# Queries and keys of the second and third layer: from the natural tile to the stacks by twelve SBUF to SBUF transfers a job, without the DRAM buffer

## The diff under test

For units of the second and third layer the store is gone. Behind the wait for the low part, SyncE issues twelve transfers from `natural` straight into the stack: for each of the three parts four transfers, each from 32 partitions to 32 other partitions with 2 KB a partition. Each counts on the slot's semaphore, so that a job adds 12 to it instead of 3. The first and the fourth layer keep the way through DRAM.

```diff
+                bounced = UNITS[u][0].name in (0, 3)
+                stored_before[u, job] = 16 * stores_on[slot]
+                stores_on[slot] += bounced
+                moves_on[slot] += {("K", 0): 6, ("K", 3): 12}.get((job[0], UNITS[u][0].name), 3) if bounced else 12
...
+                if name in (1, 2):
+                    stack = KS if job[0] == "K" else QS
+                    sp.wait_ge(lo_done, splits[u, job] + 1)
+                    for quad, part in enumerate((HI, LO, HI) if job[0] == "Q" else (HI, HI, LO)):
+                        for r in range(4):
+                            dst = stack[32 * quad:32 * quad + 32, par, 8 * n + 2 * r:8 * n + 2 * r + 2, :]
+                            sp.dma_start(f32(dst), f32(NAT[32 * r:32 * r + 32, slot, part, :]).rearrange("p (s n) -> p s n", n=TOK)
+                                         ).then_inc(nat_moved[slot], 16)
+                    return
                 sp.wait_ge(nat_stored[slot], stored_before[u, job] + 16)
...
-                elif op[0] == "J" and op[1:] in nat_slot:
+                elif op[0] == "J" and op[1:] in nat_slot and UNITS[op[1]][0].name in (0, 3):
                     do_store(*op[1:])
```

More of the change, by code:

```diff
@@ L302, in build @@
     nat_slot, moved_before, moved_after, stored_before = {}, {}, {}, {}
-    moves_on = [0] * NAT_SLOTS
+    moves_on, stores_on = [0] * NAT_SLOTS, [0] * NAT_SLOTS
     for n, op in enumerate(script):
@@ L337, in build @@
                 moved_before[u, job] = 16 * moves_on[slot]
-                stored_before[u, job] = 16 * (len(nat_slot) // NAT_SLOTS - (len(nat_slot) % NAT_SLOTS == 0))
-                moves_on[slot] += {("K", 0): 6, ("K", 3): 12}.get((job[0], UNITS[u][0].name), 3)
+                bounced = UNITS[u][0].name in (0, 3)
+                stored_before[u, job] = 16 * stores_on[slot]
+                stores_on[slot] += bounced
+                moves_on[slot] += {("K", 0): 6, ("K", 3): 12}.get((job[0], UNITS[u][0].name), 3) if bounced else 12
                 moved_after[u, job] = 16 * moves_on[slot]
```

## What the kernel has to compute

```python
# second layer (L1)
a = _layer_norm(audio_kv, ln_gamma, ln_beta)
Q = (hidden_states @ Wq.T).reshape(B, Tt, HEADS, HEAD_DIM).transpose(0, 2, 1, 3)
K = (a @ Wk.T).reshape(B, Ta, HEADS, HEAD_DIM).transpose(0, 2, 1, 3)
V = (a @ Wv.T).reshape(B, Ta, HEADS, HEAD_DIM).transpose(0, 2, 1, 3)
scores = jnp.einsum('bhtd,bhsd->bhts', Q, K) * scale
attn = jax.nn.softmax(jnp.where(mask, scores, -inf), axis=-1)
out = jnp.einsum('bhts,bhsd->bhtd', attn, V)
...
# third layer (L2): the same with layer_norm on the query side and biases, then
y = jax.nn.gelu(layer_norm(hidden, ln2_w, ln2_b) @ fc_w + fc_b, approximate=True)
return residual + y @ proj_w + proj_b
```

## The kernel as it stood

| what | value |
|---|---|
| time, median of 3 runs | 753.14 us |
| profiled execution, slowest core (6) | span 754.3 us |
| spans of the 8 cores | 736.0 to 754.3 us |
| PE busy | 642.1 us (85%) |
| ACT, DVE, POOL busy | 328.3, 423.3, 241.3 us |
| PE idle ahead of the scores (L585) until a transfer into `key_stack` landed | 21.0 us in 6 waits |
| chain that ended last: share of `bounce<-natural`, of `key_stack<-bounce` | 5%, 2% |
| store of a job to `bounce` (512 KB), issue to landing | 3.9 us median |
| load of a part into a stack (256 KB), issue to landing | 3.9 to 4.5 us median |
| one issue of such a load on SyncE (L1505) | 303/432/1152 ns min/median/max |

### Profiler output for the unedited kernel

One profiled execution on the slowest core, in us unless ns is written; L12 is line 12 of the kernel. 1 busy time (PEld: TensorE's weight loads), 2 busy tenths in 40 slices (PEclk: granted clock), 3 DMA queues, 4 the chain that ended last, 5 costly groups with the idle time before them and its releaser, 6 DMA issues.

```text
span 754.3 us, 11929 instructions; the slowest of 8 cores (736.0 to 754.3 us)
## 1 busy us (share of the span) xinstructions
PE 642.1 (85%) x4665; PEld 476.5 (63%) x4665; DVE 423.3 (56%) x799; ACT 328.3 (44%) x591; POOL 241.3 (32%) x213
## 2 busy tenths in 40 slices
PE   4597888798989968697887977789999969999996
PEld 3364555464657656575755755577888867777774
DVE  5866565465863363156257354755666437565754
ACT  2045347356585456327506513524342333454341
POOL 5502154124155033517602633643443210020101
PEclk9769789898999977988989987979999997999999
DMA  5707006215024621752452467115332053400000
GB/s 124 180 20 193 19 16 157 85 45 112 21 66 126 158 68 57 223 171 82 120 160 86 119 187 182 36 32 136 109 113 83 27 138 101 119 8 2 29 1 29
DMA packets 50712, 70.50 MB, mean 93 GB/s; under 512 B 6764, under 2 KB 21696, under 8 KB 50656
## 3 DMA queue, kind: packets, MB, share of 16 engines
q1 hardware_dynamic: 43504, 57.94, 29.1%
q10 hardware_dynamic: 7152, 11.80, 5.1%
HBM read 51.22 MB, written 16.25 MB: 89 GB/s over the span
## 4 chain that ended last, share of the span: by engine, by line
PE 38%; DMA 9%; DVE 5%; ACT 3%; POOL 3%; issue 1%; SPq 1%; DVEq 0%; POOLq 0%; ACTq 0%
PE jobs L290 9%; PE attended L656 6%; PE scores_t L290 5%; DMA bounce<-natural 5%; PE scores_t L621 4%; PE scores L585 4%; PE attended L290 3%; PE scores L290 3%; PE scores_t L626 3%; DMA key_stack<-bounce 2%; DMA weights_k_raw<-w_wk 2%; DMA weights_b_raw<-w_wo 1%; SPq L1505 1%; PE scores_t L605 1%; DVE x_split L1098 1%
## 5 line engine op out<-in xcount | busy, mean ns | idle before, releaser
L833 ACT ACTIVATE probs<-scores_t 128x512 f32<-128x512 f32 x256 | 148.1, 599 | 150.6 <-PE scores_t L626 149.6
L1028 DVE TENSOR_REDUCE minus_max<-scores 128x1 fp32r<-128x512 f32 (+1 forms) x192 | 125.8, 678 | 106.6 <-PE scores L585 105.6
L585 PE MATMUL scores<-key_stack,query_stack 97*128 97x256 f32 (+1 forms) x384 | 127.5, 399 | 52.5 <-DMA key_stack<-bounce 21.0
L585 PEld LDWEIGHTS scores<-key_stack,query_stack 97*128 97x128 f32 x384 | 71.9, 216 | 102.0 <-issue 41.0
L626 PE MATMUL scores_t<-query_stack,key_stack 101*128 101x256 f32 (+1 forms) x512 | 113.0, 307 | 17.8 <-ACT probs L833 17.5
L626 PEld LDWEIGHTS scores_t<-query_stack,key_stack 101*128 101x128 f32 (+1 forms) x512 | 100.1, 209 | 38.7 <-ACT probs L833 23.1
L1037 DVE RECIPROCAL reciprocals<-attended 128x128 f32<-128x128 f32 x80 | 74.3, 942 | 58.0 <-PE attended L656 58.0
L656 PE MATMUL attended<-probs,ones 128*32 128x256 f32 x1024 | 79.0, 432 | 2.9 <-DVE reciprocals L1037 2.9
L656 PE MATMUL attended<-probs,values 128*32 128x256 f32 x1024 | 74.5, 412 | 0.0
L853 ACT ACTIVATE query_stack<-scores_t 5x512 fp32r<-5x512 f32 (+2 forms) x48 | 35.1, 732 | 64.3 <-PE scores_t L605 63.2
L1018 DVE CUSTOM_DVE_ANT_0 scores<-scores,mask_clamped 128x256 f32<-128x256 f32 x128 | 51.2, 447 | 19.2 <-PE scores L585 18.6
(11 more groups left out here) (184 smaller groups left out, 980.0 us busy)
## 6 DMA issues: line engine op xcount, KB each, us to landing
bounce<-natural SPq DMA_DIRECT2D x28, 512.0 KB, 3.9
query_stack<-bounce SPq DMA_DIRECT2D x48, 256.0 KB, 4.5
key_stack<-bounce SPq DMA_DIRECT2D x24, 256.0 KB, 3.9
ff_chunk_raw<-w_fc SPq DMA_DIRECT2D x16, 256.0 KB, 2.7
ff_chunk_raw<-w_proj SPq DMA_DIRECT2D x16, 256.0 KB, 2.7
key_stack<-bounce SPq DMA_DIRECT2D x24, 128.0 KB, 4.2
ctx_raw<-ctx SPq DMA_DIRECT2D x4, 512.0 KB, 6.8
weights_b_raw<-w_wk ACTq DMA_DIRECT2D x2, 1024.0 KB, 8.3
```

What stands on the lines that cost most here:

```text
L585: last = pe.matmul(SB[:, n % 2, i * layer.keys:(i + 1) * layer.keys], stack_q(u, ROW1 + 1, qt, q0 + i * P, P), keys, start=True, stop=True)
L833: act.activation(PR[:, steps[u, s] % 2, j, :], AB[:, v % 2, :], ACT.Exp, scale=layer.scale).then_inc(act_done, 1)
L1028: dve.tensor_reduce(dst, src, AX.X, ALU.max, negate=True).then_inc(maxima_done, 1)
```

## On the chip

The edit cost 2.3% of the run time.

The changed kernel takes 772.92 us (median of 5 runs, lowest 769.80), the kernel before 753.14 us. The ratio is 1.0227, with a 95% interval of 1.0175 to 1.0280: slower by 2.3%, or about 17 us; the two medians lie 19.8 us apart. One of the five runs of the changed kernel (805.95 us), and two of the seven of the kernel before beside the experiments (799 us), had one die at a granted clock of 0.77 to 0.79, and all ratios leave them out.

What follows compares the result with a forecast made beforehand. TensorE was taken as the bound except where units 5, 6 and 7 wait for SyncE's serial work. 1.7 us won and 2.6 and 2.5 lost make 3.4 lost; with unit 4's 0 to 3, 753.1 + 4 = 757 us, range 743 to 765.

Steps and rivals of the forecast that it cites:

- the mechanism of serial issues: SyncE's queue: the store's landing (3.9 us median) goes, but twelve issues stand where four stood, 7.4 us per job.
- the sum: Whole kernel: 3.4 us lost over units 5 to 7, plus unit 4's estimate, taken as 753.1 + 4 = 757 us.
- unit 4: Second layer's first unit: twelve issues push back the gathers of the first layer's moments, 0 to 3 us, mostly hidden.
- TensorE's own busy time: TensorE: no term given; the sum holds only starts of units 5 to 7 and unit 4's delayed gathers.
- 0.59 us for an issue and 2.0 us for the landing: SyncE's new transfers: 0.59 us per issue, about 0.62 with the gap; landing adds 2.0 us.
- hardly less: SyncE, per job: twelve issues, 7.4 us, take hardly less than the DRAM round trip they replace.
- rival of 0.43 us an issue: SyncE issues at 0.43 to 0.45 us, 5.3 us a job: about 12 us won, 741 us; faster by over 0.5%: 0.30.
- 1.7 us won for unit 5: Unit 5's start, needing two jobs: 318.2 against 319.9, so 1.7 us won.
- 2.6 and 2.5 us lost for units 6 and 7: Unit 6, needing four jobs by step 2: 395.5 against 392.9; unit 7: 453.0 against 450.5.

## Review

### Why the change cost 17 to 20 us, and where the prediction held and failed

The changed kernel took 772.9 us instead of 753.1. The main cause is the number of issues. SyncE's queue issues one after another, and a transfer with both ends in SBUF takes it 0.58 to 0.59 us, 0.62 us from start to start. Twelve a job take 7.3 to 8.5 us, four jobs 31 us without a pause; before, a store, its landing and three loads took about 7 us a job. TensorE needs the transfers of a unit's first two jobs ahead of its first score matmuls, and those of the other two (`Q1` and `K1`) ahead of step 2; it waited 36.7 us for the stacks instead of 23.4. Units 4 and 5 are the second layer's two sequences, 6 and 7 the third's. With half as many transfers of twice the size (rows landing in other places) the kernel took 732.0 us, with twelve of half the size 770.8 us, against 772.9 for the change and 752.5 to 753.1 for the kernel before. With twelve loads from DRAM in place of three, of the same bytes, it took 792.5 us.

- The prediction said slower, 757 us in a range of 743 to 765; measured were 772.9. The direction and the mechanism of serial issues were right, the size was not. In the traces the changed kernel ends 18.7 us behind where the sum had 4. Of this, 1.6 us lie ahead of anything that was changed, 4.4 at unit 4, 3.5 and 3.3 at units 6 and 7, nothing net at unit 5, and 6.0 between and behind the starts of the units. Two terms failed most: unit 4, and TensorE's own busy time, which the sum put at nothing.
- It took 0.59 us for an issue and 2.0 us for the landing from the gathers of the first layer's moments, the kernel's only SBUF to SBUF series. This held: 0.575 us on some cores, 0.59 on the others, and 2.0 us. It called twelve of them, 7.4 us, "hardly less" than what they replace; in the kernel before the jobs followed each other at 6.4 to 7.9 us, so it was rather more. Its rival of 0.43 us an issue, 741 us, fell; an issue lasts 0.42 us only where the twelve transfers read from DRAM (792.5 us with the store kept). The Trainium skill's page "DMA: Bandwidth & Descriptors", section "Anatomy of one DMA", puts the fixed cost of a DMA issued from GpSimd at about 2.0 us, mostly the wait until the last byte is confirmed. The transfers here are issued by SyncE and come out near it, at 1.9, 2.0 and 2.3 us from issue to landing for 32, 64 and 128 KB. In the traces these landings overlap: the next issue starts after 0.62 us, while a transfer lands after 2.0. The issues don't overlap.
- It let the first unit of the second layer (unit 4) lose only 0 to 3 us, "mostly hidden by slack", and the sum had room for 0.6. It looked at the gathers that the issues push back, and not at `K1`, which stands behind two query jobs and eight gathers in the same queue: step 2's scores came 4.4 us later relative to step 0, with a new wait of 4.2 us. With this unit alone back through DRAM these 4.4 us were gone, and the kernel took 765.4 us, 7.6 less than the changed one (3.8 by the ratios to the kernel before of each series, 1.0177 and 1.0227).
- It booked 1.7 us won for unit 5, which needs two jobs first. Measured 1.8 won at step 0, and 1.7 lost again at step 2, where `K1` was last: a second wait of 4.3 us that the kernel before did not show. Among the deadlines of a unit, the first scores and those of step 2, it checked one.
- It booked 2.6 and 2.5 us lost for units 6 and 7; measured 3.5 and 3.3. A query job that opens a unit takes 8.4 to 8.5 us instead of 7.4, with one issue of 1.3 to 1.8 us among its twelve.
- It counted waits alone and put any change of TensorE's own speed at nothing, without a reason. TensorE's waits for the stacks grew by 13.3 us (medians of the cores), and its busy time by 6.5 us with the very same matmuls; that is close to the 6.0 us that were lost outside the starts of the units. In the stretch of these units the granted clock fell. The windows of the slowest cores, kernel before first, then the changed one, then the one with six transfers (stretch, length, busy time and instructions of PE, PEld, DVE, ACT and POOL, PEclk, DMA share, GB/s):

```profile
205.00:450.00 245.00, 201.22 (x1572) 153.19 (x1570) 112.58 (x173) 121.27 (x220) 99.41 (x86) 0.89 0.43 123
```

```profile
205.00:467.00 262.00, 205.34 (x1566) 156.57 (x1558) 114.19 (x172) 120.75 (x219) 99.68 (x86) 0.86 0.31 83
```

```profile
205.00:430.00 225.00, 193.90 (x1600) 149.39 (x1598) 115.03 (x177) 123.27 (x223) 99.31 (x87) 0.94 0.38 97
```

The clock is a mean over stretches at either of two levels, 1.2 and 2.4 GHz: 0.89, 0.86 and 0.94 of full speed. TensorE was busy for 82%, 78% and 86% of the three stretches. The more it waited, the more of the stage it spent at the lower level, and 1,572, 1,566 and 1,600 matmuls took 201.2, 205.3 and 193.9 us. The Trainium skill's page "TensorE: Matmul & The Clock Gate", section "Part 1: The HAM clock gate", says that activity releases the throttle; the three rows go that way. By the means over the cores the account closes: the span grew by 17.3 us, of which 6.7 are busy time and 10.6 idle time. The idle time grew by less than the waits for the stacks, since idle time of other kinds shrank.

That the number of issues is the cause is settled by the runs on number and bytes. What was not isolated is the clock's part: no run kept the waits and changed only the clock, and what is said of it rests on the traces. One of them does not fit: with the twelve loads from DRAM TensorE waited 57.0 us for the stacks at a granted clock of 0.889, and was busy for 644.2 us, as in the changed kernel. Why an issue with both ends in SBUF lasts longer is open too, and no run gave part of the issues to another engine's queue.

### What to carry to other kernels

Where one queue issues all transfers, its time is a resource as an engine's is: count transfers times the issue's duration, from a row with both ends where yours will have them, and lay it beside the latency that it replaces. Leaving out the DRAM round trip paid here (about 20 us at twelve transfers each way), but nine more issues a job cost more than it gave. Check every point at which the consumer waits, also those at which it doesn't wait now, and with what else stands in the queue; then allow for more busy time where waits are added: here 13.3 us more of waits for the stacks went with 6.5 us more of busy time for the same matmuls.

### What the runs showed of the hardware

- An issue on SyncE lasted 0.575 us with both ends in SBUF and 0.42 us for the same shape from DRAM; 32, 64 and 128 KB made no difference (0.575, 0.575, 0.576 us on cores 3, 7 and 5). With both ends in SBUF it was 0.575 us on all odd cores and 0.591 on all even ones in the changed kernel.
- Here and there an issue lasted much longer: on the slowest core of the changed kernel 6 of the 192 new ones, with 1.2 to 1.8 us, four of them in the first job of a unit.
- TensorE's busy time moved with its waits in the profiled executions: waits of 8.5, 23.4 and 36.7 us (medians of the cores) went with 631.0, 637.7 and 644.2 us busy, at granted clocks of 0.922, 0.911 and 0.899. It did not go on in proportion: with the twelve loads from DRAM waits of 57.0 us went with 644.2 us busy, at 0.889.
